# First macro reordered, two tiles' rows of the last table brought in by SyncE, and a fourth macro that gathers 17 features

### Which function is being tuned?

```python
e = jnp.stack([tbl_0[ids[:, 0]], tbl_1[ids[:, 1]], ..., tbl_26[ids[:, 26]]], axis=1)   # (2048, 27, 128)
dot = jnp.einsum('bnd,bmd->bnm', e, e)
z = dot.reshape(2048, 27 * 27)[:, [i * 27 + j for j in range(1, 27) for i in range(j)]]  # 351 pairs
h = jnp.concatenate([z, dense_ctx], axis=1)
h = jnp.maximum(h @ W_top1 + b_top1, 0.0)       # 367 -> 512
h = jnp.maximum(h @ W_top2 + b_top2, 0.0)       # 512 -> 256
return h @ W_top3                               # 256 -> 1
```

### What does the change do?

- `GATHER_ALL` gets macro 5 as well: four macros have 17 gathered features a tile, and their sixth look-up is gone.
- For tiles 9 and 13 the rows of the last table come by 128 single transfers each, issued by SyncE, which reads nine ids at a time into registers, between its loads of id rows. GpSimd issues the rest.
- First macro: the first look-up is split by table (`look_up_first`), rests come ahead of most one-hot rows, and tile 0's gathered rows are transposed group by group between look-ups; the last table is rounded ahead of macro 0.
- The ids are spread with fp32r operands instead of fp32 ones; their cast copy lies in the last table's buffer.
- Three buffers of id rows instead of two; `y_row` becomes a part of `weighed_h2`, so VectorE waits for the store of the previous y before it weighs h2.

```diff
...
-GATHER_ALL = (2, 4, 6)
+GATHER_ALL = (2, 4, 5, 6)
+BY_ROW = (9, 13)
 GROUP = 4
...
         weighed_h2 = sb("weighed_h2", [P, MACRO])
-        y_row = sb("y_row", [1, MACRO])
+        y_row = weighed_h2[0:1, :]
...
         first_ids = feats_t[0:NGR, 0:2, :].bitcast(i32).rearrange("p c b -> p (c b)")
-        first_ids_f = feats[:, :, :].rearrange("p h i -> p (h i)")[0:NGR, 0:2 * MACRO]
+        first_ids_f = table_hi[NO - 1][:, :, :].rearrange("p c d -> p (c d)")[0:NGR, 0:2 * MACRO]
...
                 use = look_no[m, g]
-                if use >= NGR + 2:
-                    sp.wait_ge(ids_shifted, use - 1)
-                sp.dma_start(id_rows[use % 2][:, 0:n * MACRO].rearrange("p (f b) -> p f b", f=n),
-                             ids_t[m:m + 1, k:k + n, :].broadcast_to([P, n, MACRO])).then_inc(ids_in[use % 2], 16)
+                if use >= NGR + ID_ROWS:
+                    sp.wait_ge(ids_shifted, use - ID_ROWS + 1)
+                sp.dma_start(id_rows[use % ID_ROWS][:, 0:n * MACRO].rearrange("p (f b) -> p f b", f=n),
+                             ids_t[m:m + 1, k:k + n, :].broadcast_to([P, n, MACRO])).then_inc(ids_in[use % ID_ROWS], 16)
+            def load_single_rows(lo):
+                hi = min(lo + AT_A_TIME, len(BY_ROW) * P)
+                if lo >= hi:
+                    return
+                table = tables[one_hot[-1]]
+                _, places = nc.values_load_multi_w_load_instructions(
+                    single_index[:, lo:hi], engines=[mybir.EngineType.SP], min_val=0, max_val=table.shape[0] - 1,
+                    skip_runtime_bounds_check_because="ids are numbers of rows, as for the gathers of GpSimd")
+                for i, at in zip(range(lo, hi), places):
+                    sp.dma_start(single_rows[i // P][i % P:i % P + 1, :], table[bass.ds(at, 1), :]
+                                 ).then_inc(single_rows_in[i // P], 16)
...
+            AT_A_TIME = 9
             sp.dma_start(first_ids, ids_t.rearrange("m f b -> (m f b)")[0:NGR * 2 * MACRO].rearrange("(g i) -> g i", g=NGR)
                          ).then_inc(first_ids_in, 16)
             for k in range(NO):
                 load_table(k)
+            sp.dma_start(single_index, single_t).then_inc(single_index_in, 16)
+            done = 0
             for g in range(NGR):
                 load_ids(1, g)
+                if g >= ID_ROWS:
+                    sp.wait_ge(single_index_in, 16)
+                    load_single_rows(done)
+                    done += AT_A_TIME
             sp.wait_ge(lo_made, NO)
             load_weights()
             for m in range(2, MACROS):
-                load_ids(m, 0)
-                for g in range(1, NGR):
+                for g in range(NGR):
                     load_ids(m, g)
-                if m >= 3:
-                    store_y(m - 3)
+                    if m >= 3 and g == 3:
+                        store_y(m - 3)
+                    if (m, g) in look_no:
+                        load_single_rows(done)
+                        done += AT_A_TIME
+            assert done >= len(BY_ROW) * P
             store_y(LAST - 2)
...
                     pe.wait_ge(ids_shifted, g - 1)
-                nc.tensor.matmul(prod[:, g % 2, :], ident[0:NGR, g:g + 1].broadcast_to([NGR, P]), first_ids_f,
+                nc.tensor.matmul(prod[:, g % 2, :], group_of_row[:, g:g + 1].broadcast_to([NGR, P]), first_ids_f,
                                  start=True, stop=True).then_inc(ids_spread, 1)
             def turn_rows(t, first=0, last=None):
                 for g in range(first, len(row_groups(t)) if last is None else last):
-                    use = turn_no[t, g]
                     bank = open_bank(("turn", t, g))
-                    pe.wait_ge(rows_in[use % RING], rows_due[use])
+                    if (t, g) in pool_no:
+                        buffer = rows[pool_no[t, g] % RING]
+                        pe.wait_ge(rows_in[pool_no[t, g] % RING], rows_due[t, g])
+                    else:
+                        buffer = single_rows[BY_ROW.index(t)]
+                        pe.wait_ge(single_rows_in[BY_ROW.index(t)], 16 * P)
                     for i in range(row_groups(t)[g][1]):
-                        done = nc.tensor.transpose(bank[:, i * P:(i + 1) * P], rows[use % RING][:, i * DIM:(i + 1) * DIM],
-                                                   ident[:, :])
+                        done = nc.tensor.transpose(bank[:, i * P:(i + 1) * P], buffer[:, i * DIM:(i + 1) * DIM], ident[:, :])
                     done.then_inc(turned_rows, 1)
...
                         products(t, quads[u], quads[u + 1])
+            def look_up_first():
+                k, n = GROUPS[0]
+                bank = open_bank(("look", 0, 0))
+                for i in range(n):
+                    pe.wait_ge(lo_made, k + i + 1)
+                    for u in range(UNITS[0]):
+                        pe.wait_ge(hot_made, u + 1)
+                        for part in range(2):
+                            c = part * UNITS[0] + u
+                            at = (part * n + i) * MACRO
+                            seen = hot[u % HOTS][0:ROWS_P, at:at + MACRO]
+                            half = bank[:, i * MACRO:(i + 1) * MACRO]
+                            nc.tensor.matmul(half, table_hi[k + i][0:ROWS_P, c, :], seen,
+                                             start=(c == 0 and i == 0), stop=False, skip_group_check=True)
+                            last = nc.tensor.matmul(half, table_lo[k + i][0:ROWS_P, c, :], seen,
+                                                    start=False, stop=(c == CHUNKS[k] - 1), skip_group_check=True)
+                        if i == n - 1:
+                            last.then_inc(hot_used, 1)
...
                     look_up(m, 4)
-                turn_rows(2 * m)
-                if m == 0:
-                    look_up(m, 4)
                 if (m, 5) in look_no:
                     look_up(m, 5)
+                if m > 0:
+                    turn_rows(2 * m)
                 if 1 < m < LAST:
...
-            pe.wait_ge(first_ids_cast, 1)
+            pe.wait_ge(first_ids_cast, 2)
             spread_ids(0)
             spread_ids(1)
-            for g in range(EARLY):
-                look_up(0, g)
-                spread_ids(g + 2)
+            look_up_first()
+            spread_ids(2)
+            spread_ids(3)
+            look_up(0, 1)
+            for g in range(TG):
+                if g + 4 < NGR:
+                    spread_ids(g + 4)
+                turn_rows(0, g, g + 1)
+                if g + 2 < NGR - 1:
+                    look_up(0, g + 2)
             for m in range(MACROS):
...
                 act.wait_ge(table_in[k], 32)
+                if k == NO - 1:
+                    act.wait_ge(ids_spread, NGR)
                 nc.scalar.copy(table_hi[k][0:ROWS_P, :, :], coming[k]).then_inc(hi_made, 1)
...
                 if m == 0:
-                    copy_turned(0, 0, 3)
-                    round_table(NO - 1)
-                    copy_turned(0, 3)
                     shift_ids(1, 0)
                     copy_looked_up(0, 4)
+                    copy_turned(0, 3)
                 else:
                     pack_both(m - 1)
                     shift_ids(m + 1, 0)
                     copy_looked_up(m, 4)
-                    copy_turned(2 * m)
                 shift_ids(m + 1, 1)
                 if (m, 5) in look_no:
                     copy_looked_up(m, 5)
+                if m > 0:
+                    copy_turned(2 * m)
                 if m < LAST:
...
             round_table(2)
+            shift_ids(0, 2)
             round_table(3)
-            shift_ids(0, 2)
+            copy_looked_up(0, 0)
             round_table(4)
             round_table(5)
-            copy_looked_up(0, 0)
             shift_ids(0, 3)
+            copy_looked_up(0, 1)
+            copy_turned(0, 0, 1)
             round_table(6)
             round_table(7)
-            copy_looked_up(0, 1)
             shift_ids(0, 4)
             round_table(8)
             copy_looked_up(0, 2)
+            copy_turned(0, 1, 2)
             round_table(9)
+            round_table(10)
             shift_ids(0, 5)
             copy_looked_up(0, 3)
+            copy_turned(0, 2, 3)
             for m in range(MACROS):
...
             dve.wait_ge(consts_made, N_CONSTS)
+            nc.vector.tensor_copy(group_of_row[:, :], ident[0:NGR, 0:NGR]).then_inc(first_ids_cast, 1)
...
                     dve.wait_ge(l3_full, u)
+                    dve.wait_ge(y_out, u * 16)
                 nc.vector.tensor_scalar(weighed_h2[:, :], h2[:, 0, :], w3_sb[:, 0:1], None, ALU.mult
...
-            for g in range(NGR - 1):
-                make_hot(0, g, 0, 2)
+            make_hot(0, 0, 0, 2)
+            make_rest(0)
+            make_hot(0, 0, 2, 3)
+            make_rest(1)
+            make_hot(0, 0, 3)
+            for g in range(1, NGR - 1):
                 make_rest(2 * g)
```

(53 more changed lines are left out.)

### Where does the old version spend its time?

One profiled execution on the slowest core, in us unless ns is written; L12 is line 12 of the kernel. 1 busy time (PEld: TensorE's weight loads), 2 busy tenths in 40 slices (PEclk: granted clock), 3 DMA queues, 4 the chain that ended last, 5 costly groups with the idle time before them and its releaser, 6 DMA issues.

```text
span 360.9 us, 13652 instructions
## 1 busy us (share of the span) xinstructions
PE 348.7 (97%) x6180; PEld 312.8 (87%) x6180; DVE 241.5 (67%) x271; ACT 163.3 (45%) x345; POOL 256.3 (71%) x272
## 2 busy tenths in 40 slices
PE   4899999999999999999999999999999999998987
PEld 1778988999999999999899889999999899996876
DVE  4797997889087944989277962889548890971321
ACT  5478636463427444462535535282342734351402
POOL 6788777777777777777777777777777777777300
PEclk9999999999999999999999999999999999999999
DMA  7995448344232423344232522424332442222100
GB/s 208 257 264 133 109 104 224 82 113 118 53 84 82 119 70 81 85 113 112 58 84 57 143 70 53 114 82 119 84 81 55 121 95 53 55 58 56 34 4 1
DMA packets 17545, 35.08 MB, mean 97 GB/s; under 512 B 5778, under 2 KB 7067, under 8 KB 17488
## 3 DMA queue, kind: packets, MB, share of 16 engines
q0 software_dynamic: 8384, 17.19, 19.7%
q1 hardware_dynamic: 8560, 16.76, 17.5%
q10 hardware_dynamic: 544, 0.27, 0.3%
HBM read 34.19 MB, written 0.01 MB: 95 GB/s over the span
## 4 chain that ended last, share of the span: by engine, by line
PE 92%; DVE 5%; ACT 1%; issue 1%; DVEq 0%
PE look L362 25%; PE look L364 22%; PE prod L384 14%; PE mlp L397 11%; PE look L342 7%; PE mlp L403 7%; DVE table_lo L702 3%; PE look L463 2%; PE mlp L392 2%; DVE hot L715 1%; PE prod L333 1%; PE mlp L442 1%; ACT shifted L574 1%; PE look L403 1%; ACT emb L583 0%
## 5 line engine op out<-in xcount | busy, mean ns | idle before, releaser
L313 POOL DMA_INDIRECT rows<-in_tbl,index x262 | 255.3, 974 | 80.9 <-issue 78.3
L715 DVE TENSOR_SCALAR hot<-shifted 125x1056 fp32r<-125x1056 f32 (+3 forms) x185 | 195.6, 1104 | 79.1 <-PE look L364 70.5
L362 PE MATMUL look<-hot,table_hi 125*128 125x256 f32 x690 | 176.9, 295 | 4.0 <-DVE table_lo L702 3.4
L364 PE MATMUL look<-hot,table_lo 125*128 125x256 f32 x690 | 168.4, 282 | 0.0
L362 PEld LDWEIGHTS look<-hot,table_hi 125*128 125x128 f32 x690 | 131.0, 190 | 13.5 <-DVE table_lo L702 7.8
L364 PEld LDWEIGHTS look<-hot,table_lo 125*128 125x128 f32 x690 | 131.3, 190 | 0.2
L574 ACT ACTIVATE shifted<-id_rows,shifts 125x512 f32<-125x512 int32 (+1 forms) x78 | 50.8, 705 | 43.7 <-DVE hot L715 42.4
L583 ACT COPY emb<-look 128x256 f32<-128x256 f32 (+1 forms) x90 | 33.7, 463 | 70.3 <-PE look L364 47.9
L384 PEld LDWEIGHTS prod<-emb 128*26 128x26 f32 x4096 | 44.3, 103 | 13.6 <-issue 2.6
L384 PE MATMUL prod<-emb 128*26 128x26 f32 x4096 | 54.2, 191 | 1.2 <-issue 0.7
L397 PE MATMUL mlp<-feats_t,w_sb 128*128 128x256 f32 x168 | 39.0, 385 | 0.9 <-DVE feats_t L723 0.9
(11 more groups left out here) (52 smaller groups left out, 96.8 us busy)
## 6 DMA issues: line engine op xcount, KB each, us to landing
id_rows<-in_ids_t SPq DMA_DIRECT2D x35, 256.0 KB
rows<-in_tbl,index POOLq DMA_INDIRECT x262
emb<-in_tbl SPq DMA_DIRECT2D x5, 448.0 KB
byj<-in_tbl SPq DMA_DIRECT2D x2, 448.0 KB
w_sb<-in_tbl SPq DMA_DIRECT2D x2, 448.0 KB
emb<-in_tbl SPq DMA_DIRECT2D x1, 560.0 KB
id_rows<-in_ids_t SPq DMA_DIRECT2D x4, 128.0 KB
w_sb<-in_w SPq DMA_DIRECT2D x2, 256.0 KB
```

The source lines that it names most:

```text
L313: nc.gpsimd.indirect_dma_start(out=rows[r][:, i * DIM:(i + 1) * DIM], out_offset=None, in_=tables[order[first + i]], in_offset=bass.Indire ...
L362: nc.tensor.matmul(half, table_hi[k + i][0:ROWS_P, c, :], seen, start=(c == 0 and i == 0), stop=False, skip_group_check=True)
L364: last = nc.tensor.matmul(half, table_lo[k + i][0:ROWS_P, c, :], seen, start=False, stop=(c == CHUNKS[k] - 1), skip_group_check=True)
L715: nc.vector.tensor_scalar(hot[x % HOTS][0:ROWS_P, 0:pieces * PIECE].rearrange("p (a b) -> p a b", b=PIECE), shifted[use % 2][0:ROWS_P, 0:p ...
```

### How long did it take before?

| what | before |
|---|---|
| time, median of 3 (lowest to highest) | 362.57 us (362.22 to 362.74) |
| profiled execution: time, span | 362.72 us, 360.9 us |
| busy: TensorE, its weight loads | 348.7 us (97%), 312.8 us |
| busy: VectorE, ScalarE, GpSimd | 241.5, 163.3, 256.3 us |
| GpSimd's 262 gathers: busy, mean | 255.3 us, 974 ns |
| GpSimd idle ahead of gathers | 80.9 us, of which 78.3 us "issue" |
| TensorE's granted clock, mean DMA rate | full in all 40 slices, 97 GB/s |
| chain of waits, share of the span | TensorE 92%, VectorE 5%, ScalarE 1% |

### What was expected?

The prediction took GpSimd's gathers as the bound at the end: of TensorE's 5 to 6 us gain only the 2.2 us slack would show, 362.6 - 2.2 = 360.4 us, range 358.2 to 362.8.

### What happened to the run time?

The edit cost 0.63% of the run time.

| | before | changed |
|---|---|---|
| median of 4 runs (lowest to highest) | 362.39 us (362.11 to 362.74) | 365.51 us (364.13 to 366.34) |
| ratio, 95% interval | | 1.0063 (1.0033 to 1.0093) |
| profiled execution: time, span | 362.72, 360.9 us | 364.13, 362.3 us |
| TensorE busy, look-up matmuls | 348.7 us, 1,380 | 343.1 us, 1,328 and 32 in `look_up_first` |
| last gather done | 337.7 us | 339.1 us |

The kernel became slower by 0.63%, about 2.3 us, although TensorE is busy 5.6 us less. The medians of the table are 3.1 us apart and the profiled executions 1.4 us: the profiled execution of the changed kernel is the fastest of its four, so its trace shows a part of the loss only.

The account below looks back on a forecast made before the run.

Parts of the forecast that it names:

- the 5 to 6 us: Up to the last transposes: TensorE's total gain, from the first macro (3 to 4 us) and macro 5 (about 2.2 us).
- The start: First macro: tile 0's transposes in VectorE's time and cheaper spreading of ids bring the second macro forward 3 to 4 us.
- GpSimd as the floor: Last macros: TensorE waits for rows of GpSimd's 262 gathers, so only about 2.2 of 5 to 6 us show.
- the slack: Last gathered rows: there at 339.5 us, wanted by TensorE at 341.7 us, which leaves 2.2 us.
- everything behind the last transposes: End of the kernel: the work behind the transpose of the last gathered rows stays as before.
- Macro 5 without its last look-up: Macro 5: twenty matmuls at 0.12 us go and two transposes come, a TensorE gain of about 2.2 us.
- The rival that was named: SyncE's transfers delay id rows or y stores 0.4 us in six macros: 362.8 us, or about 365; same 0.13, slower 0.15.

### Why was the prediction wrong: a wait that ScalarE's order makes, and a first macro that gained nothing?

**What made the kernel slower.** In macros with 17 gathered features the change lets ScalarE shift the next macro's second group of ids (1.3 us) before it copies the even tile's transposed rows out of PSUM. Transposes and look-ups share four banks, so the fifth transposed group waits for the first copy: 0.91 or 0.92 us in each of the four macros, 3.67 us of a span that grew by 1.4 us. With the copies put first again and nothing else touched, those waits were gone, each of the four stretches between the two tiles' transposes was 1.2 to 1.4 us shorter, 5.2 us in all, and the kernel took 361.28 us, ratio 0.9960 (0.9932 to 0.9988), where the whole change stood at 1.0063 (1.0033 to 1.0093). With the new order alone put into the kernel before, three such waits of 0.90 or 0.91 us appeared and the ratio was 1.0098 (1.0063 to 1.0133). This is the main cause. The prediction had no term for it: it put the reordering of the later macros at nothing, and there it read only TensorE's and GpSimd's work. Of the 5 to 6 us by which TensorE was to be ahead at the last transposes nothing was left: they started 2.1 us later than before. Five groups through four banks, and ScalarE's program order in the diff, would have shown it, with 1.3 us for the shift and 0.68 us for a copy in the trace of the kernel before.

**The start was to bring 3 to 4 us; it brought 0.1.** Tile 1's transposes started at 53.05 us against 53.15. The mechanism was sound: tile 0's transposes did move into VectorE's time, and the 2.87 us ahead of the last rest vanished. But ScalarE's order gave it away in another place. The third shift of ids was put ahead of the rounding of table 3. That shift waits for the spreading matmul, which TensorE does only behind the whole first look-up; ScalarE idled 3.68 us for it, VectorE 3.30 us for the rounding, TensorE 3.31 us for the rest. ScalarE's timeline in the changed kernel, then TensorE's:

```profile
14.66 1.27 ACT L644 ACTIVATE shifted<-prod,shifts 125x512 f32<-125x512 f32 x2 [3.68 <-PE prod L372]
15.81 1.04 ACT L618 CAST table_hi<-byj 125x1024 fp32r<-125x1024 f32 x1
...
18.17 0.38 PE L404 MATMUL look<-hot,table_hi 125*128 125x256 f32 x1 [3.31 <-DVE table_lo L776]
```

The granted clock then fell. The windows of the changed kernel, then of the kernel before (stretch, length, busy time and count of TensorE, weight loads, VectorE, ScalarE, GpSimd, then the granted clock, the DMA share and GB/s):

```profile
14.00:18.20 4.20, 0.89 (x5) 0.33 (x3) 1.31 (x2) 3.54 (x6) 3.29 (x4) 1.00 1.04 278
18.20:24.00 5.80, 5.80 (x33) 5.52 (x33) 5.80 (x8) 2.70 (x5) 4.62 (x4) 0.71 1.03 290
```

```profile
14.00:18.20 4.20, 4.11 (x28) 3.15 (x27) 4.20 (x5) 1.30 (x3) 3.48 (x3) 1.00 1.02 256
18.20:24.00 5.80, 5.70 (x41) 4.74 (x40) 5.53 (x8) 4.47 (x7) 4.88 (x4) 1.00 1.04 267
```

TensorE was busy 0.89 of 4.20 us, and in the next stretch its mean granted clock was 0.71: part of it at 1.2 GHz, where look-up matmuls start every 0.21 us (from 19.35 to 22.55 us), the rest at 2.4 GHz, every 0.12 us. That agrees with the Trainium skill, "TensorE: Matmul & The Clock Gate", section "What's actually happening": the array runs at half clock unless its own activity releases it. The column does not show every such stretch: the matmuls of the first look-up also start every 0.21 us, from 10.11 to 13.69 us in the kernel before and from 8.26 to 12.27 us in the changed one, where it reads 1.00. With table 3 rounded first and nothing else touched, TensorE did not idle ahead of that look-up, which started at 15.16 us, and waited 0.76 us ahead of the next; the granted clock was 1.00 in both stretches, and tile 1's transposes started at 49.41 us, 3.6 us sooner than in the changed kernel and 3.7 us sooner than before. So the size that was forecast is there, behind one line of ScalarE's program. The three other timed runs of the change had a mean granted clock of 0.991 against 0.995 in the profiled one, and took 1.1 to 2.2 us longer. A longer stretch at half clock is not shown to explain this: with the copies of the later macros put first, four runs at 0.990 took 360.74 to 361.05 us and three at 0.995 took 360.52 to 362.29 us.

**GpSimd as the floor.** The forecast was that TensorE would gain 5 to 6 us and then wait for the last gathers. In the changed kernel this did not happen: the last gather was done at 339.1 us and its rows were used at 343.6. The mechanism is real nonetheless. With both of ScalarE's orders restored TensorE waited 0.34 us for the last rows, 1.75 us behind the last gather, and the kernel took 360.38 us, ratio 0.9899 (0.9838 to 0.9959). The prediction had estimated the same 1.75 us for landing, partly by luck, since it took it from the load of the indices, another kind of transfer; three other waits for gathered rows ended 1.66 to 1.69 us behind the gather. With only table 3's rounding put first again (363.60 us), 3.6 us of lead shrank to 0.67 us over waits for rows in tiles 1, 3 and 5. What the prediction missed in it: the slack is short at the first tiles as well as at the last, since GpSimd starts slowly while VectorE makes rests (gathers of up to 1.97 us instead of 0.94). Nor does everything behind the last transposes stay, as was assumed: from them to the end of the span it was 19.3 us before, 18.7 us in the changed kernel, and 20.0 us with both orders restored, where TensorE paused twice, 1.32 us in all, for nothing that the profile shows.

**Macro 5 without its last look-up** was forecast at 2.2 us and came to 2.04 us in the changed kernel (1.12 us net in the stretch, and 0.92 us of wait in it) and to 2.51 us with the copies put first. This term held.

**The rival that was named, that SyncE's row transfers delay the id rows or the stores of y, did not happen.** The trace lists nobody that waited for the single rows: SyncE issues nine in about 3.6 us, the last at 254.2 us, for tile 13, which is transposed from 302.5 us on. Nor does VectorE's wait for the store of y ahead of weighing h2 show. The time ended on the slower side by another way.

### What carries over to other kernels?

Read a reordering on every engine's program that it touches, and for each moved instruction ask whose buffer it now holds up: here 1.3 us of harmless work on an engine that is 45% busy made the bottleneck wait 0.9 us each time, because five groups pass through four banks. In a start-up where four engines hand work on in a ring, find which engine's next instruction waits for something that another does only at the end of a long block; everything queued behind it waits too. And a gain on one engine is worth only the slack against the next one, taken at every place where the two meet, the first as well as the last.

### What was not expected of the hardware?

Gathers take longer beside VectorE's work in the first macro. In the kernel before, a gather beside a rest and the one-hot rows behind it took 1.97 us and one after the last rest 0.94 us (GpSimd's timeline, then that of the changed kernel):

```profile
15.75 1.97 POOL L313 DMA_INDIRECT rows<-in_tbl,index  x1 [0.30 <-issue]
...
42.00 0.94 POOL L313 DMA_INDIRECT rows<-in_tbl,index  x1 [0.30 <-issue]
```

```profile
11.19 1.87 POOL L352 DMA_INDIRECT rows<-in_tbl,index  x1 [0.30 <-issue]
...
14.71 0.94 POOL L352 DMA_INDIRECT rows<-in_tbl,index  x1 [0.30 <-issue]
```

In the changed kernel the gather at 11.19 us had a rest (11.01 to 12.24) beside it and little else, and took 1.87 us. The loading of the tables at the same time is not the reason: the gather at 14.71 us took 0.94 us with VectorE idle, while the DMA share was 1.04, and in the kernel before another gather beside a rest, at 31.39 us, took 1.97 us with a DMA share of 0.18. The rests read two SBUF tensors, and the Trainium skill, "GPSIMD Engine Reference", section "1. Specifications", has GpSimd share its SBUF interfaces with VectorE and contend with instructions of that kind; the trace agrees, with 1.87 us beside a rest and 0.94 us without. How much is lost differs between executions with the same start: in the changed kernel the 29th gather began at 46.38 us, with only the copies of later macros put first it began at 43.67 us. There the gather at 5.46 us took 0.94 us and the two one-hot rows beside it 1.47 us; in the changed kernel the gather at 5.52 us took 1.45 us and the two one-hot rows 1.29 us. What decides it was not tried. GpSimd does not catch up later: the last gather was done at 339.1 us in the one and at 335.8 us in the other, so such a difference moves the floor of the whole kernel by about 3 us.
